# Gated cross-attention: selecting the weighted values of two batches at once

## The edit

Two batches of a pair are copied into one `pvs` of [128, 8 heads, 2, 64], batch `n` at `n % 2`, and selected together: eight matmuls of 128 stationary columns a pair in place of eight of 56 a batch. Reciprocal, product and addition run once a pair on 128 rows. `pvs` is set to 1.0 once at the start, since its columns 56 to 63 and 120 to 127 are never written. The product of a batch's first tile now waits itself for the copy of PV, and from the second pair on the copy waits for the selection of the pair before.

```diff
--- before.py
+++ after.py
@@ -118,7 +118,7 @@
         kt = sb("kt", [P, KT_BUFS, CHUNKS_K, P], F16)
         prob = sb("prob", [P, 2, H * N])
         q_sq = prob[:, 0, 0:2 * CT * H * DH].rearrange("p (b h d) -> p b h d", b=2, d=DH)
-        pvs = sb("pvs", [P, HQ * N])
+        pvs = sb("pvs", [P, HQ, 2, HALF])
         rden = sb("rden", [P, H])
         att = sb("att", [P, H, DH])
 
@@ -432,7 +432,7 @@
                 if t > 0:
                     pe.wait_ge(f_rep, T)
                 else:
-                    pe.wait_ge(att_done, B)
+                    pe.wait_ge(att_done, PAIRS)
                 for c in range(IC):
                     nc.tensor.matmul(XK[:, 256:256 + FH], xt2[:, c], wg_t[:, c], start=(c == 0),
                                      stop=(c == IC - 1))
@@ -509,9 +509,6 @@
         def part_banks(c):
 
             return (XC, Y) if c % 2 == 0 else (XK, PV)
-
-        def batch_rows(par):
-            return slice(HALF * par, HALF * par + N)
 
         block = stack.enter_context(nc.Block())
 
@@ -573,6 +570,7 @@
 
 
             nc.gpsimd.memset(v9[:], 1.0)
+            nc.gpsimd.memset(pvs[:], 1.0)
             nc.gpsimd.memset(xs[:, 0], 0.0)
             nc.gpsimd.memset(q_t[:, :, PAIRS], 0.0)
             nc.gpsimd.memset(pr[:], 0.0)
@@ -696,7 +694,10 @@
             def weighted_out(n):
 
                 act.wait_ge(pv_done, n + 1)
-                nc.scalar.copy(pvs[:], PV[:, 0:HQ * N]).then_inc(pvs_ready, 1)
+                if n >= 2:
+                    act.wait_ge(sel_done, n // 2)
+                nc.scalar.copy(pvs[:, :, n % 2, 0:N], PV[:, 0:HQ * N].rearrange("p (h n) -> p h n", h=HQ)
+                               ).then_inc(pvs_ready, 1)
 
             act.wait_ge(s_fill, 2)
             for T in range(-AHEAD_T, NT + 2):
@@ -835,36 +836,33 @@
                 dve.wait_ge(hi_done, T + 1)
                 nc.vector.tensor_tensor(parts[:, :, :, 1], hat, parts[:, :, :, 0], ALU.subtract).then_inc(lo_done, 1)
 
-            def end_reciprocal(n):
-                rows = batch_rows(n % 2)
-                dve.wait_ge(sel_done, n + 1)
-                nc.vector.reciprocal(rden[rows], sums[rows, :, DH]).then_inc(den_done, 1)
-
-            def end_weighted(n):
-                rows = batch_rows(n % 2)
-                dve.wait_ge(den_done, n + 1)
+            def end_reciprocal(t):
+                dve.wait_ge(sel_done, t + 1)
+                nc.vector.reciprocal(rden[:], sums[:, :, DH]).then_inc(den_done, 1)
+
+            def end_weighted(t):
+                dve.wait_ge(den_done, t + 1)
                 nc.vector.scalar_tensor_tensor(
-                    att[rows], sums[rows, :, 0:DH], tg[rows, 0:1], rden[rows].rearrange("p (h o) -> p h o", o=1)
-                    .broadcast_to((N, H, DH)), ALU.mult, ALU.mult).then_inc(att_done, 1)
-
-            def end_add(n):
-                rows = batch_rows(n % 2)
-                dve.wait_ge(att_done, n + 1)
-                row = xs[rows, n // 2 + 1].rearrange("p (i l d) -> p l i d", i=4, l=HQ)
-                nc.vector.tensor_tensor(row, row, att[rows].rearrange("p (l i) d -> p l i d", i=4), ALU.add
+                    att[:], sums[:, :, 0:DH], tg[:, 0:1], rden[:].rearrange("p (h o) -> p h o", o=1)
+                    .broadcast_to((P, H, DH)), ALU.mult, ALU.mult).then_inc(att_done, 1)
+
+            def end_add(t):
+                dve.wait_ge(att_done, t + 1)
+                row = xs[:, t + 1].rearrange("p (i l d) -> p l i d", i=4, l=HQ)
+                nc.vector.tensor_tensor(row, row, att[:].rearrange("p (l i) d -> p l i d", i=4), ALU.add
                                         ).then_inc(x1_done, 1)
 
-            def end_stats(n):
-
-                dve.wait_ge(x1_done, n + 1)
-                nc.vector.bn_stats(stats[:, 1, n // 2 + 1], xs[:, n // 2 + 1]).then_inc(ln_stat, 1)
+            def end_stats(t):
+
+                dve.wait_ge(x1_done, t + 1)
+                nc.vector.bn_stats(stats[:, 1, t + 1], xs[:, t + 1]).then_inc(ln_stat, 1)
 
             context_lo(0)
             dve.wait_ge(q_done, CHUNKS)
             nc.vector.memset(PV[:], 1.0).then_inc(pv_init, 1)
             dve.wait_ge(s_tanh, 1)
             for T in range(-AHEAD_T, NT + 2):
-                n, late = T // TILES - 1, T % TILES
+                t, late = T // (2 * TILES) - 1, T % (2 * TILES)
                 if is_rows(T + AHEAD_P):
                     keys_out(T + AHEAD_P)
                     keys_ms(T + AHEAD_P)
@@ -874,24 +872,24 @@
                     keys_lo(T + AHEAD_N)
                 if 0 < T + 1 + AHEAD_T < NT:
                     context_lo(T + 1 + AHEAD_T)
-                if 0 <= n < B - 1:
+                if 0 <= t < PAIRS - 1:
                     if late == 2:
-                        end_reciprocal(n)
+                        end_reciprocal(t)
                     if late == 3:
-                        end_weighted(n)
+                        end_weighted(t)
                     if late == 4:
-                        end_add(n)
-                    if late == 5 and n % 2:
-                        end_stats(n)
+                        end_add(t)
+                    if late == 5:
+                        end_stats(t)
 
             norm_variance(dve, 2)
 
             norm_root(dve, 2, 6 + 3 * CHUNKS)
             normed(xn2[:], 1, 0).then_inc(f_xn, 1)
-            end_reciprocal(B - 1)
-            end_weighted(B - 1)
-            end_add(B - 1)
-            end_stats(B - 1)
+            end_reciprocal(PAIRS - 1)
+            end_weighted(PAIRS - 1)
+            end_add(PAIRS - 1)
+            end_stats(PAIRS - 1)
             norm_variance(dve, 3)
             ffn_vector(dve)
 
@@ -998,6 +996,8 @@
                 tile = T % TILES
                 pe.wait_ge(expa_done, T + 1)
                 pe.wait_ge(expb_done, T + 1)
+                if tile == 0 and T > 0:
+                    pe.wait_ge(pvs_ready, T // TILES)
                 for at, heads in SLOTS:
                     for quad in range(4):
                         h = quad * HQ + at
@@ -1009,15 +1009,15 @@
                 if tile == TILES - 1:
                     tail.then_inc(pv_done, 1)
 
-            def select(n):
-
-                pe.wait_ge(pvs_ready, n + 1)
-                if n > 1:
-                    pe.wait_ge(att_done, n - 1)
+            def select(t):
+
+                pe.wait_ge(pvs_ready, 2 * t + 2)
+                if t > 0:
+                    pe.wait_ge(att_done, t)
                 for h in range(HQ):
                     a = h - max(at for at, _ in SLOTS if at <= h)
                     tail = nc.tensor.matmul(
-                        XK[batch_rows(n % 2), h * SEL_W:(h + 1) * SEL_W], pvs[:, h * N:(h + 1) * N],
+                        XK[:, h * SEL_W:(h + 1) * SEL_W], pvs[:, h].rearrange("p b n -> p (b n)"),
                         ident[:].rearrange("p (i r) -> p i r", r=32)[:, :, a * VW:a * VW + VW],
                         start=True, stop=True)
                 tail.then_inc(sel_done, 1)
@@ -1035,8 +1035,8 @@
                         pe.wait_ge(expa_done, T)
                         pe.wait_ge(expb_done, T)
                     score(T)
-                if T > TILES and T % TILES == 1:
-                    select(T // TILES - 1)
+                if T > 2 * TILES and T % (2 * TILES) == 1:
+                    select(T // (2 * TILES) - 1)
                 if is_rows(T - 1):
                     weigh(T - 1)
```

## The program it belongs to

```python
# x (32, 56, 256), ctx (32, 1500, 256), 32 heads of 8
def xattn(x, context, Wq, Wk, Wv):
    q = x @ Wq.T;  k_raw = context @ Wk.T;  v_raw = context @ Wv.T
    kv = concat([k_raw, v_raw], -1).reshape(b, m, NHEADS, HEAD_DIM, 2)   # k = kv[..., 0], v = kv[..., 1]
    q, k = _rmsnorm(q), _rmsnorm(k)                                      # over each head's 8 values
    attn = softmax(einsum('bhnd,bhmd->bhnm', q, k) * HEAD_DIM ** -0.5)
    return einsum('bhnm,bhmd->bhnd', attn, v).transpose(0, 2, 1, 3).reshape(b, n, 256)

x = x + tanh(g_xattn[0]) * xattn(_layernorm(x), ctx_2048, Wq, Wk, Wv)    # the change acts here
x = x + tanh(g_ffn[0]) * ffn(_layernorm(x), W_gate, W_qkv)               # causal attention, 16 heads of 16
```

## The kernel as it stood

| | before |
|---|---|
| median of 3 runs | 1425.79 us (1421.57 to 1427.94) |
| profiled execution, its own time | 1419.98 us |
| its span in the trace | 1418.2 us |
| TensorE matmul busy | 1352.4 us (95%) |
| TensorE weight load busy | 958.7 us (68%) |
| VectorE busy | 1197.6 us (84%) |
| ScalarE busy | 1174.7 us (83%) |
| GpSimd busy | 428.0 us (30%) |
| mean granted TensorE clock | 0.991 |
| chain of waits that ended last | TensorE 89%, ScalarE 3%, VectorE 3%, DMA 3% |
| the chain's share of selection (L1019) | 2% |
| longest waits of VectorE in 200 to 1200 us | 107.7 us, for ScalarE's squares (L680) |
| longest waits of ScalarE in 200 to 1200 us | 80.9 us, for the projection (L981) |

### Profiler output for the unedited kernel

One profiled execution on the slowest core, in us unless ns is written; L12 is line 12 of the kernel. 1 busy time (PEld: TensorE's weight loads), 2 busy tenths in 40 slices (PEclk: granted clock), 3 DMA queues, 4 the chain that ended last, 5 costly groups with the idle time before them and its releaser, 6 DMA issues.

```text
span 1418.2 us, 63522 instructions
## 1 busy us (share of the span) xinstructions
PE 1352.4 (95%) x26474; PEld 958.7 (68%) x26474; DVE 1197.6 (84%) x2876; ACT 1174.7 (83%) x2587; POOL 428.0 (30%) x1186
## 2 busy tenths in 40 slices
PE   3679999999999999999999999999999999988997
PEld 2447777777777777777777777777777677755664
DVE  6858888888888888888888888888888888867996
ACT  2759989998989889989999999989999989883453
POOL 1023333333333333333333333333333333321121
PEclk9989999999999999999999999999999999999999
DMA  6038887687898788878878787788877878760000
GB/s 126 5 70 135 133 125 134 128 133 127 130 130 133 125 130 126 134 126 133 127 132 131 125 133 129 133 127 133 129 130 130 126 129 134 128 85 4 15 18 20
DMA packets 462008, 159.47 MB, mean 112 GB/s; under 512 B 408331, under 2 KB 461723, under 8 KB 461726
## 3 DMA queue, kind: packets, MB, share of 16 engines
q1 hardware_dynamic: 461726, 155.42, 67.5%
HBM read 52.86 MB, written 1.84 MB: 39 GB/s over the span
## 4 chain that ended last, share of the span: by engine, by line
PE 89%; ACT 3%; DVE 3%; DMA 3%; issue 1%; SPq 1%; DVEq 0%; ACTq 0%
PE Y L981 37%; PE PV L1004 23%; PE XC L924 9%; PE S L991 8%; DMA kt<-kp 2%; PE XK L1019 2%; PE Y L445 2%; PE S L469 2%; PE XK L441 1%; PE PV L487 1%; ACT prob L693 1%; PE S L476 1%; DMA wn_kv<-in_L_xattn_Wv_dram 1%; PE S L950 1%; PE S L466 1%
## 5 line engine op out<-in xcount | busy, mean ns | idle before, releaser
L693 ACT ACTIVATE prob<-S 125x896 f32<-125x896 f32 x768 | 666.5, 931 | 5.1 <-PE S L991 5.1
L1004 PE MATMUL PV<-prob,v 125*27 125x168 f32 (+1 forms) x9216 | 372.6, 295 | 1.1 <-ACT prob L693 1.1
L809 DVE COPY kc<-Y 128x256 f32<-128x256 f32 x384 | 162.9, 424 | 138.2 <-ACT ksq L680 134.6
L1004 PEld LDWEIGHTS PV<-prob,v 125*27 125x27 f32 (+1 forms) x9216 | 246.5, 103 | 47.0 <-ACT prob L693 1.3
L981 PE MATMUL Y<-w_hi,cth 128*128 128x512 f32 x768 | 272.0, 435 | 6.2 <-DVE kc L809 5.0
L836 DVE TENSOR_TENSOR kp<-khat,kp 128x512 f16<-128x512 f32 x384 | 266.0, 693 | 13.3
L588 POOL TENSOR_TENSOR kme<-kms,c_eps 128x64 f32<-128x64 f32 x192 | 83.7, 436 | 589.2 <-DVE kms L813 589.2
L981 PE MATMUL Y<-w_hi,ctl 128*128 128x512 f32 x768 | 242.1, 396 | 0.0
L981 PE MATMUL Y<-w_lo,cth 128*128 128x512 f32 x768 | 241.4, 395 | 0.0
L677 ACT COPY v<-Y 128x256 f32<-128x256 f32 x384 | 143.6, 374 | 104.1 <-PE Y L981 103.5
L991 PEld LDWEIGHTS S<-q_t,kt 32*128 32x128 f16 x12288 | 105.8, 91 | 147.9 <-issue 137.9
(11 more groups left out here) (144 smaller groups left out, 1311.7 us busy)
## 6 DMA issues: line engine op xcount, KB each, us to landing
cx<-in_ctx_dram SPq DMA_DIRECT2D x384, 125.0 KB
kt<-kp SPq DMA_TRANSPOSE x384, 3.6
xs<-in_x_dram SPq DMA_DIRECT2D x4, 448.0 KB
out_dram<-xs SPq DMA_DIRECT2D x32, 56.0 KB
wn_qkv<-in_L_ffn_W_qkv_dram SPq DMA_DIRECT2D x1, 768.0 KB, 11.4
xs<-in_x_dram SPq DMA_DIRECT2D x4, 64.0 KB
wn_q<-in_L_xattn_Wq_dram SPq DMA_DIRECT2D x1, 256.0 KB, 8.0
wn_kv<-in_L_xattn_Wk_dram SPq DMA_DIRECT2D x1, 256.0 KB, 9.2
```

The lines of the kernel that those rows point to most:

```text
L693: nc.scalar.activation(dst, S[0:MT, 2 * half:2 * half + 2, 0:448], ACT.Exp, scale=DH ** -0.5).then_inc(done, 1)
L809: nc.vector.tensor_copy(kc[:, T % K_BUFS], Y[:, 0:256].rearrange("p (h d) -> p h d", d=DH)).then_inc(y_free, 1)
L1004: tail = nc.tensor.matmul(PV[32 * quad:32 * quad + heads * VW, at * N:(at + heads) * N], v9[0:MT, T % VB, h * VW:(h + heads) * VW], prob[0 ...
```

## A guess before measuring

The prediction took TensorE, busy 95% of the span, to bound the main loop. Savings of 1.4 and 0.9 us less 0.5 us at the end made 1.8 us, hence 1424.0 us, range 1416.5 to 1430.5 us.

## Timing with the edit

Change in run time: -0.54%.

The changed kernel took 1416.22 us (median of six runs, 1414.84 to 1417.87) against 1425.5 us before (six runs, 1421.57 to 1427.94). The ratio is 0.9946 with a 95% interval of 0.9925 to 0.9967, which is 4.7 to 10.7 us less, 7.7 us at the ratio.

The account below looks back on a forecast made before the run.

Parts of the forecast that it names:

- The instructions that VectorE saves are worth nothing by themselves: Main loop: VectorE waits for others there, so saving 15 or so reciprocals, products and additions was to gain nothing.
- the term of 0.5 us: Loop's end: the last pair's joint selection finishes later than VectorE asked for the old one, giving some 0.5 us back.
- The rival: After even batches: ScalarE's copy of PV stalls TensorE, adding 9.4 us, 1433.4 us; slower by over 0.5% had chance 0.07.
- the 1.4 us from the shorter selections: Inside the loop: a joint selection takes 1.79 us against 1.88 us for two, saving 1.4 us over 15 pairs.
- the 0.9 us: Last pair: its even batch's selection of 0.94 us leaves the loop, a saving.
- cheaper records: Selection: a record costs less than the gate logits' 112 ns, say 93 ns, saving some 5 us more.
- Within 0.5%: Whole kernel: the time changes by no more than 0.5% either way, chance 0.81.

## Afterwards

### Why the prediction was right about a small gain and wrong about its cause

**The main cause.** The kernel became faster because VectorE no longer has instructions on rows 64 to 119 between those on all rows. Neighbouring VectorE instructions of 0.42 us overlap: on the same rows they start 0.33 to 0.34 us apart. Before, an odd batch's reciprocal, product and addition ran on rows 64 to 119, and starts at a change of rows came 0.44 to 0.46 us apart, without the overlap; an addition cost 0.25 us more there than on rows 0 to 55. VectorE was then late with the copy of the keys that frees the projection's bank, and TensorE waited 0.49 us a pair of batches (steps of 3.17 and 3.28 us in place of 2.98 us), 15 x 0.49 = 7.4 us in the loop. With these three joined to 128 rows and the selection left as it was, a pair took 73.44 us, as in the changed kernel (73.45 us; 73.91 us before), and the kernel 0.9951 (0.9931 to 0.997) of before. With the selection alone joined, it took 1.001 (0.9992 to 1.0028). Three extra instructions of those sizes put into the changed kernel brought no stall on rows 0 to 55 and 0.54 us a pair in two steps on rows 64 to 119. Put behind each other on rows 64 to 119, the three started 0.27 and 0.30 us apart, and only the first start and the two behind the last of them were late.

The page "VectorE: DVE Perf Modes" of the Trainium skill (Two Vector instructions with no wait between them) has this rule: an instruction starts only when all earlier ones have finished, if its input starts in another group of 32 rows than the last input from the same memory (SBUF or PSUM), or its output in another than the last output into it. The traces agree: the late starts come 0.01 to 0.03 us after the end of the instruction before. They agree in detail too. Behind an addition on rows 64 to 119, which reads SBUF, two starts are late (0.44 and 0.46 us): the copy, by its output, and the reduction, by its input. Behind the reciprocal of the kernel before, which reads PSUM, only the copy is (0.40 us behind a reciprocal of 0.36 us, then 0.34 us); behind the extra reciprocal, which reads SBUF, the reduction is late again (0.45 us).

**"The instructions that VectorE saves are worth nothing by themselves": this is the step that failed.** That VectorE waits for others on average (84% busy, 107.7 us of waits for ScalarE's squares in 1000 us) was read as room everywhere. Counted as instructions, it held: as many extra ones on rows 0 to 55 cost no step anything. But in the steps of an odd batch's product and addition VectorE had no room left, and TensorE waited for it there. The step lengths of the trace before show it, 0.49 us once a pair, and the prediction has no term for them.

**The selection's size.** The prediction had 112 ns a record with 128 stationary columns, from the gate logits, and so 1.79 us a pair and a gain of 1.4 us. Measured were 119 ns and 1.90 us against 1.88 us: nothing. That the load binds was right: a record went from 59 to 119 ns when only its stationary columns grew, from 56 to 128. The last pair's even selection did leave the loop (0.94 us).

**The end.** The last pair's joint selection was expected to give 0.5 us back. Take the stretch from the start of the last copy of PV to the first gate logits of the second part. With the last pair selected batch by batch it took 3.04 us before the change, and 2.93 us in the changed kernel with this part alone put back. With the joint selection at a granted clock of 1.00 (the share of TensorE's full speed) it took 3.62 us in both of two kernels that differ from the changed one only by extra VectorE instructions earlier; the selection took 1.99 us of it. So the term of 0.5 us was nearly right. But in the changed kernel's profiled execution the stretch took 4.99 us, because the selection ran at a low granted clock and took 3.36 us. These are stretches of the changed kernel (us, then busy us of TensorE's matmuls, weight loads, VectorE, ScalarE, GpSimd, the granted clock, DMA share and GB/s):

```profile
1265.00:1269.00 4.00, 2.51 (x70) 1.70 (x51) 0.00 (x0) 2.59 (x5) 0.00 (x0) 1.00 0.01 4
1268.69:1272.05 3.36, 3.36 (x17) 3.36 (x18) 0.94 (x4) 0.27 (x2) 0.00 (x0) 0.55 0.00 0
1269.00:1272.00 3.00, 3.00 (x16) 3.00 (x16) 0.94 (x4) 0.00 (x0) 0.00 (x0) 0.51 0.00 0
1272.00:1276.00 4.00, 3.41 (x16) 3.04 (x15) 2.35 (x7) 0.37 (x1) 0.00 (x0) 0.50 0.00 0
```

The granted clock is 0.51 and 0.50, the 1.2 GHz level, through most of the selection and the first feed-forward products, after a stretch in which TensorE was busy 2.51 of 4 us. The same goes on behind the logits: from there to the end the changed kernel's span has 141.1 us, that of before 138.6 us. In the eight profiled executions this last part took 137.1 to 138.6 us in the three that select the last pair batch by batch, and 139.7 to 141.9 us in the five that select it jointly. Whether the joint selection brings the low clock on, or the clock would have been low there in any case, no run shows.

**The rival, a stall of the next weighted product behind the copy of PV after even batches, didn't come.** The step in which it would lie lasts 2.98 us in the changed kernel, as its neighbours do.

**The sum.** Of the forecast's terms, the 1.4 us from the shorter selections didn't exist, the 0.9 us held, and the end cost 1.95 us in place of 0.5 us in the profiled executions, and 2.5 us more behind the first logits; 7.4 us that were in no term took their place. The forecast of 1424.0 us missed the measured 1416.22 us by 7.8 us, just below the range that began at 1416.5 us; the ratio applied to the 1425.79 us known beforehand, 1418.1 us, lies in it. That is luck: the lower part of the range was there for cheaper records, and the records were dearer. "Within 0.5%", given 0.81, was missed by a hair: the ratio is 0.54% below one, and its interval spans the bound.

### What to carry to other kernels

Before calling an engine's work free because it waits on average, look at the lengths of the pipeline's steps, one by one. A step that is longer than its neighbours without more work on the bound engine is a place where that engine waits; the last instructions of the others before it show for whom. On VectorE, here, it paid to keep neighbouring instructions on rows that start at the same place. Putting those that start elsewhere behind each other saves late starts, but three in one step still made TensorE wait 0.65 us. Halving the number of matmuls by more stationary columns gained nothing here, since the stationary load set the pace.

### What the hardware showed that was not expected

- VectorE's next instruction on the same rows starts 0.33 to 0.34 us after one of 0.42 us; after a change from rows 0 to rows 64 or back it starts 0.44 to 0.46 us after it, 0.01 to 0.03 us behind its end. One addition on rows 64 to 119 costs 0.25 us more than on rows 0 to 55.
- In fp32 a selection record with 36 moving columns takes 59 ns with 56 stationary columns and 119 ns with 128.
- The same joint selection of 16 records took 1.99 us at a granted clock of 1.00 and 3.36 us at 0.55.
- The granted clock was 0.50 in 1272 to 1276 us, behind the loop's end, in the changed kernel, while in the kernel before it was 0.50 in 1265 to 1269 us, ahead of its end, and 0.59 in 1280 to 1284 us.
